# Three block orders written out, a norm centred by its weights, weight splits at the end of the front: one change to a four-layer vision kernel

**Profiler page.** The page is one execution under the profiler, slowest core; times in us unless marked ns, Lnnn a source line. Parts: engine busy times, 40 slices in busy tenths (PEclk is TensorE's granted clock), DMA queues, the critical chain, the costliest instruction groups (busy, mean ns, idle before and its releaser), DMA issues.

```text
span 311.7 us, 7162 instructions; the slowest of 8 cores (304.3 to 311.7 us)
## 1 busy us (share of the span) xinstructions
PE 240.2 (77%) x2762; PEld 175.8 (56%) x2762; DVE 198.0 (64%) x601; ACT 166.9 (54%) x272; POOL 90.0 (29%) x98
## 2 busy tenths in 40 slices
PE   0374866969998967758897985788679899799793
PEld 0021333547667534333796783676359878687682
DVE  0020345749779999994726787796575744866775
ACT  1010121769877999989736654527245545446351
POOL 7000022258389842693020452010202000001010
PEclk9999999999999997977955897555558999999899
DMA  6999999920100483200313000000000000000000
GB/s 139 245 241 247 237 249 237 221 58 4 28 12 23 110 277 87 66 0 2 137 34 106 2 1 2 1 0 0 0 3 0 2 0 1 3 0 2 0 7 13
DMA packets 11537, 21.78 MB, mean 70 GB/s; under 512 B 7264, under 2 KB 8560, under 8 KB 10352
## 3 DMA queue, kind: packets, MB, share of 16 engines
q1 hardware_dynamic: 11216, 21.27, 27.5%
q10 hardware_dynamic: 288, 0.07, 0.1%
HBM read 19.88 MB, written 0.39 MB: 65 GB/s over the span
## 4 chain that ended last, share of the span: by engine, by line
PE 33%; DVE 26%; issue 7%; ACT 6%; POOL 4%; POOLq 0%; DVEq 0%; ACTq 0%
PE PS L1393 9%; DVE BIG L1070 5%; PE PS L1382 5%; DVE XT L1070 4%; PE PS L1126 3%; PE PS L497 2%; DVE HO L1436 2%; ACT XT L1105 2%; PE PS L1140 1%; ACT BIG L1411 1%; DVE XS L546 1%; PE PS L670 1%; DVE BIG L484 1%; PE PS L1169 1%; DVE BIG L466 1%
## 5 line engine op out<-in xcount | busy, mean ns | idle before, releaser
L1393 PE MATMUL PS<-p_w,BIG 128*128 128x128 f32 x352 | 62.0, 305 | 6.4 <-ACT BIG L1411 2.3
L1393 PEld LDWEIGHTS PS<-p_w,BIG 128*128 128x128 f32 x352 | 52.3, 212 | 10.9 <-ACT BIG L1411 8.0
L1411 ACT ACTIVATE BIG<-PS,p_b 128x256 f32<-128x256 f32 x88 | 40.2, 473 | 31.4 <-PE PS L1382 30.5
L1382 PE MATMUL PS<-XS,WSPLIT 128*128 128x256 f32 x176 | 43.6, 347 | 2.2 <-DVE XS L546 2.2
L1105 ACT ACTIVATE BIG<-BIG 128x1408 f32<-128x1408 f32 (+3 forms) x22 | 34.7, 1596 | 7.0 <-DVE BIG L1070 7.0
L1105 ACT ACTIVATE XT<-XT 128x1408 f32<-128x1408 f32 (+3 forms) x22 | 34.5, 1598 | 1.2 <-DVE XT L1070 1.1
L1382 PEld LDWEIGHTS PS<-XS,WSPLIT 128*128 128x128 f32 x176 | 29.7, 219 | 5.2 <-DVE XS L546 2.2
L1070 DVE TENSOR_TENSOR BIG<-p_w,PS 128x1024 f32<-128x1024 f32 (+4 forms) x32 | 32.2, 1046 | 0.4 <-PE PS L1126 0.4
L1070 DVE TENSOR_TENSOR XT<-p_w,PS 128x1024 f32<-128x1024 f32 (+4 forms) x29 | 30.0, 1075 | 2.2 <-PE PS L1126 2.2
L877 PE MATMUL PS<-IMAGES,p_rowmap 112*32 112x448 f32 x112 | 16.5, 718 | 17.5 <-DMA IMAGES<-in_x 17.5
L1070 POOL TENSOR_TENSOR XT<-p_w,WORK 128x640 f32<-128x640 f32 (+3 forms) x15 | 22.4, 1499 | 15.9 <-PE PS L1126 15.9
(11 more groups left out here) (255 smaller groups left out, 415.8 us busy)
## 6 DMA issues: line engine op xcount, KB each, us to landing
IMAGES<-in_x SPq DMA_DIRECT2D x7, 1568.0 KB, 22.3
p_w<-in_w SPq DMA_DIRECT2D x2, 1024.0 KB, 4.8
...
```

Of the source, the lines that this page charges most:

```text
L1382: ins = nc.tensor.matmul(PS[:, ZBANKS[k % 3], 0:2 * GC], w1_part(n, low, c), XS[:, g, :], start=low == 0, stop=low == 1)
L1393: ins = nc.tensor.matmul(PS[:, YBANKS[Y_OF[k] % 2], block(j, P)], HB[:, k % 3, block(TI * (j % 2) + j // 2, P)], down_weights(n, c), start ...
L1411: nc.scalar.activation(HB[:, k % 3, :], PS[:, ZBANKS[k % 3], 0:2 * GC], GELU[n], bias=w[f"b1_{n}"][:, c:c + 1]).then_inc(s_hact, 1)
```

**Timings so far.**

| What | us |
|---|---|
| Device time, median of 3 runs | 312.79 |
| Lowest and highest run | 312.23, 314.18 |
| Profiled execution: span of the slowest core, first to last instruction | 311.7 |
| Spans of all 8 cores in it | 304.3 to 311.7 |
| Median over the profiled span (what lies around it) | 1.1 |
| PE busy (2762 matmuls) | 240.2 |
| DVE busy | 198.0 |
| ACT busy | 166.9 |
| POOL busy | 90.0 |

**Task.**

```
h = tokens(x, W, b)                      # two-level Haar maps of 64 images, resized to 8x8, 64 tokens of 64 features
h = h + attn0(layernorm(h))              # scores(t,i) = sum_e sigmoid(u_i + q_t + c_t)_e * w0_e, causal; c from a running sum
h = h + ffn0(layernorm(h))               # experts chosen per image by the mean over its tokens
h = h + attn1(layernorm(h)); h = h + ffn1(layernorm(h))
h = h + attn2(layernorm(h)); h = h + ffn2(layernorm(h))
h = h + attn3(layernorm(h)); h = h + ffn3(layernorm(h))

layernorm(x) = (x - mean(x)) / sqrt(var(x) + 1e-5)     # over the 64 features
```

**Modification.**

**The order.** `front_plan` and its tables go. Each engine gets a string of steps that it runs in that order: `FRONT_PE`, `FRONT_ACT`, `FRONT_DVE`, `FRONT_POOL`. Banks are a table (`FRONT_BANKS`). Names on PE: R, Y, Z rows, transposes, maps of round u; F, X, U, Q features, turned tokens and sums, keys, queries of quarter q; G an item's scores; S, T, A turned scores, token part, attention of a quarter; M image means; B bias products (four parts); O `setup_aw_pe` and `own_pe` of quarters 0 to 2. On DVE and ACT: rc, yc, zc the three copies; add, sq, red, sc the first norm; xc, uc, qs the copies of sums, keys, queries; e and d half 0 and half 1 of an item (p is half 0 on POOL); g the sigmoid; mask, stk, hin, asq, ared, own, asc, mean the attention and second norm. A step may stand on another engine than before: keys of quarters 0 to 2 (uc), the sums of quarter 3 (xc3), the turned scores of quarters 1 and 2 (stk) and the scalings of quarters 2 and 3 (sc) are on DVE now; POOL has half 0 of 35 items instead of 27.

**The second norm.** The attention's token part uses the centred table `TOKWC` and bias `TOKBC`, and the values `XAK` are centred already. So the sum L1224 (after: L1158) is the centred `h`, and `ln_head` goes. Squares and scalings read `H`. The mean that this core's own tokens still need comes from 16 small matmuls (`token_means_pe`) and three DVE instructions (`add_own_means`).

**Splits.** ACT's and DVE's splits stand at the end of the front (`wa0`, `wa1`, `wd0`, `wd1`): all eight experts and `setup_dve` are now ahead of `pooled_dve`.

**SP.** Image 7 is issued ahead of `keys(0)`, and the late weights ahead of `keys(2)` and `keys(3)`.

The core of the diff (the orders as the strings have them, cut):

```diff
-        def ln_head(v, S, i, g, src, st, mid=None, n=TJ):
...
+        def token_means_pe(pe):
+            for q in range(NQ):
+                for r in range(4):
+                    ins = nc.tensor.matmul(PS[32 * r:32 * r + 32, 0, 64 + 8 * q:72 + 8 * q], ZS[:, q, r, :, :].rearrange("p h i -> p (h i)"),
+                                           TOKSUM[:, 0:8], start=True, stop=True)
+            ins.then_inc(s_mean, 1)
...
-        ITEM_WAIT = (4, 0, 0, 0, 1, 0, 0, 0, 0, 0, 0, 0, 0, 1, 0, 0, 0, 0, 1, 0, 0, 0, 0, 0, 4, 0, 7, 4, 0, 0, 0, 0, 0, 0, 0, 0,
...
+        FRONT_PE = ("R0 Y0 R1 Z0 Y1 Z1 F0 R2 Y2 X0 R3 U0 Y3 Z2 Z3 F1 Q0 R4 Y4 X1 R5 U1 Q1 G0 Y5 G1 Z4 G2 Z5 G3 F2 G4 S0 "
...
+                    "G39 G40 G41 G42 A2 G43 B2 S3 T3 A3 M1 O0 M2 M3 B3")
...
+                    "asq3 mean1 wa0 mean2 mean3 wa1 aw0")
...
+                    "ared2 own2 hin3 ared3 own3 asc3 wd0 wd1")
...
+                    "p23 p24 p25 p26 p27 p28 p30 p31 p32 p33 p34 arstd0 p36 p37 p38 p40 p41 p42 arstd1 arstd2 arstd3")
...
+        def tokens_below_pe(pe, q):
+            x = ring.claim(pe, ("at", 0, q), [(ln1["centred"], q + 1)])
+            tokens_pe(x, q, TOKWC.rearrange("p s e -> p (s e)"), False)
...
+        def last_splits_dve(v):
+            setup_b1_dve(v)
+            for e in range(4, 8):
+                split_expert_of_2(v, e)
+            setup_dve(v)
+
+        def attended_dve(v, q):
             v.wait_ge(s_att, q + 1)
             nc.vector.tensor_tensor(HQ[q], PS[:, bank_of(("at", 0, q)), :].rearrange("p (s e) -> p s e", s=8),
-                                    w["tokb"][:, :].unsqueeze(1).broadcast_to([P, 8, D]), ALU.add).then_inc(s_hin, 1)
...
-            ln_head(v, ln1, q, q, HQ[q], LNS, XQ[q], n=QJ)
...
+                                    TOKBC.unsqueeze(1).broadcast_to([P, 8, D]), ALU.add).then_inc(ln1["centred"], 1)
...
             keys(0)
-            image(7)
-            for q in range(1, NQ):
-                keys(q)
+            keys(1)
             for name in late:
                 sp.dma_start(w[name][:], a[name]).then_inc(s_late, 16)
+            keys(2)
+            keys(3)
...
-                if SPLIT_FROM[2] <= t < SPLIT_FROM[2] + 5:
-                    split_expert_of_2(v, 3 + t - SPLIT_FROM[2])
-                if t == SPLIT_FROM[2] + 5:
-                    setup_dve(v)
```

More of the change, by code:

```diff
@@ new lines, in steps, with engine_of @@
+        def steps(order):
+            for name in order.split():
+                i = name.rstrip("0123456789")
+                yield i, int(name[len(i):] or 0)
+        def engine_of(kind, count):
+            return ["ACT" if (kind, i) in set(steps(FRONT_ACT)) else "DVE" for i in range(count)]
+        POOL_HALF = [("p", x) in set(steps(FRONT_POOL)) for x in range(len(ITEMS))]
+        POOLED = [sum(POOL_HALF[:x + 1]) for x in range(len(ITEMS))]
+        ROWS_ON, YT_ON, ZS_ON = engine_of("rc", UN), engine_of("yc", UN), engine_of("zc", UN)
@@ L846, in build @@
+        for kind, of in FRONT_BANKS.items():
+            for i, b in enumerate(of):
+                BANKS[kind, 0, i] = (b, b + 1) if kind == "xic" else (b,)
         BANKS["base", 0, 0] = (5,)
-        BANKS["own", 0, 0] = [(b,) for b in (2, 3, 4) if b not in FRONT_BANKS["xm", 0, NQ - 1] + FRONT_BANKS["at", 0, NQ - 1]][0]
+        SPLIT_FROM = (9, 4)
         s_img = [sem(f"images_loaded_{i}") for i in range(4)]
@@ L852, in build @@
         s_yt = sem("rows_transposed")
-        ln0, ln1 = ({x: sem(f"ln{n}_{x}") for x in ("sum", "centred", "squared", "var", "rstd", "out")} for n in (0, 1))
+        ln0, ln1 = ({x: sem(f"ln{n}_{x}") for x in ("centred", "squared", "var", "rstd", "out")} for n in (0, 1))
         s_key = [sem(f"keys_moved_{q}") for q in range(NQ)]
@@ L1213, in attend_dve @@
             for half in range(2):
-                rows, keys = slice(4 * half, 4 * half + 4), keys_of(q, half)
+                rows, keys, ni = slice(4 * half, 4 * half + 4), keys_of(q, half), 16 * (q + 1)
                 ins = nc.vector.tensor_tensor(SS[:, rows, 0:keys], score_half(q, half), MASK[:, rows, 64 - ni:64 - ni + keys], ALU.mult)
             ins.then_inc(s_ss, 1)
-            if q == NQ - 1:
-                split_weights_dve(v, 0)
-                split_weights_dve(v, 1)
-                for e in range(0, 3):
-                    split_expert_of_2(v, e)
@@ new lines, in front_dve @@
+        def front_dve(v):
+            for kind, i in steps(FRONT_DVE):
+                if kind == "rc":
+                    rows_copy(v, nc.vector.tensor_copy, i)
+                elif kind == "yc":
+                    turned_copy(v, nc.vector.tensor_copy, i)
+                elif kind == "zc":
+                    maps_copy(v, nc.vector.tensor_copy, i)
+                elif kind == "centre":
+                    centre_dve(v)
+                elif kind == "add":
+                    centred_dve(v, i)
+                elif kind == "red":
+                    ln_var(v, ln0, i, i, SQUARES, LNS, n=QJ)
+                elif kind == "sc":
+                    ln_scale(v, ln0, i, i, XQ[i], LNS, XQ[i], n=QJ)
+                elif kind == "xc":
+                    sums_copy(v, nc.vector.tensor_copy, i)
+                elif kind == "uc":
+                    keys_dve(v, i)
+                elif kind == "qs":
+                    queries_copy(v, nc.vector.tensor_copy, i)
+                elif kind in "ed":
+                    gate_dve(v, i, "ed".index(kind))
+                elif kind == "mask":
+                    masked_dve(v, i)
+                elif kind == "stk":
+                    scores_copy(v, nc.vector.tensor_copy, i)
+                elif kind == "hin":
+                    attended_dve(v, i)
+                elif kind == "own":
+                    own_dve_of(v, i)
+                elif kind == "ared":
+                    ln_var(v, ln1, i, i, SQUARES if i == NQ - 1 else SQ1, LNS, n=QJ)
+                elif kind == "asc":
+                    last_scale_dve(v)
+                elif kind == "wd" and i == 0:
+                    first_splits_dve(v)
+                elif kind == "wd":
+                    last_splits_dve(v)
@@ L1346, in front_sp @@
             load(scoring, s_scoring)
[L1347 removed]
+            for u in range(4, UN):
                 image(u)
             keys(0)
[L1350 to L1352 removed]
+            keys(1)
             for name in late:
                 sp.dma_start(w[name][:], a[name]).then_inc(s_late, 16)
+            keys(2)
+            keys(3)
             sp.wait_ge(s_gate, len(ITEMS))
```

417 lines of the change are left out of this document (165 added, 252 removed), and 5 rows, old and new, of tables (FRONT_DVE, FRONT_PE).

**After the run.** The kernel now needs 3.1% less time.

The changed kernel took 304.70 us (median of 4 runs, 303.10 to 306.18), beside 313.49 us for the kernel before in the same set: a ratio of 0.969, 95% interval 0.9645 to 0.9733. I had said 300.4 us, 12.4 us less than before; it is 8.8 us less.

A forecast was written before the change was run, and what follows sets the result against it. No engine was full for long in the gates, with ACT idling before 90 us. Last sigmoid's end -15.7 us, end of front +3.2, block stage 0: 312.8 - 12.4 = 300.4 us, range 294 to 309.

The forecast's parts named there:

- main case: Whole kernel: the front gains 8 to 16 us, for a time of 297 to 305 us; chance 0.68.
- First sigmoid at 48 to 51 us: Start of the gates on ACT: a sign in the changed profile, against 54.84 us before.
- At 92%, 80 us of PE take 87 us and T comes at 45 + 87 = 132: Gates: PE, fullest engine, runs at 92%; T, the last sigmoid's end, comes 15.7 us earlier than 147.68.
- ACT or PE over 90% busy from 60 us: Gates: a sign that one of these engines is over 90% busy from 60 us to the last sigmoid's end.
- POOL's wait of 10.5 us for scores: Gates: a sign that POOL's waits for scores in the 896-element halves get shorter than the 10.5 us before.
- I cost it at nothing: SP's new order, image 7 ahead of quarter 0's keys and late weights ahead of keys 2 and 3: 0 us.
- End, 19.2 us: From the last sigmoid's end (T) to the first router's first DVE instruction (P): 19.2 us for 16.0, costing 3.2.
- The head's 1.5 us there are hidden behind PE: End of the front: the shorter norm of quarter 3 saves 1.5 us on DVE, which gains nothing behind PE.
- Block stage at nothing (bounds 0 and -1): After the router's start: DVE is rid of 3.3 us of splits, but PE was busier, so 0 us gained.
- The head on DVE: Second norm's head: dropping it for three quarters, 0.69 and 0.77 us each, takes 4.4 us off DVE in the gates.
- PE at 1.2 GHz in the gates: Gates, slower rival: half of PE's 80 us at half clock adds 22 us, time 322 us; chance 0.06.
- Same fill: Gates, rival: PE filled at 81% as before, last sigmoid's end at 144 us, time 312.4 us; chance 0.17.

The follow-up runs named there:

- image7_held: The changed kernel with image 7 held on SP until 8 sigmoids are done and the late weights until 12: 297.68 us, 0.946 of the kernel before.
- head_last: The changed kernel with the sum L1158 made three times for quarter 3 alone, each waiting for the one before: 307.72 us, 0.975 of the kernel before.

**Why the prediction was right and wrong.**

- **Direction and range: right.** 304.7 lies within 294 to 309, in the main case.
- **First sigmoid at 48 to 51 us: right on the profiled core**, 48.36, and by the step that I gave: on every core it stands right behind round 4's matmuls and their copy. But I left round 4 where it was. It came earlier as well (its matmuls started at 38.3 to 46.8 us on the eight cores), so the first sigmoid is 7.3 us earlier in the mean and not 4.5, and outside 48 to 51 on six cores.
- **"At 92%, 80 us of PE take 87 us and T comes at 45 + 87 = 132": wrong for this kernel by 6 us, for a reason outside the sum.** PE lost 4.89 us where its program was loaded beside the images' traffic. With image 7 out of the way T is 131.45 on the core where it comes last. The busy times worked out were near: from 45 to 132 us, image7_held's core 3 has PE 75.4, DVE 72.7, ACT 74.6, POOL 59.4 us, where I had 80, 71.6, 75 and 62.8. So the sums of DVE, ACT and POOL stand within 3.5 us. PE had 5 us less to do than I thought and was filled at 75.4 / 87 = 87%, not 92%; the two misses cancel in the 132, which is luck. I had also put ACT's fill on PE, as the fullest engine. From 90 us on it is ACT that is: 46.09 of 50 us (92%) in the changed kernel, where PE has 42.89 (86%). The sign "ACT or PE over 90% busy from 60 us" failed with the stall (ACT 66.03 of the 78.2 us from 60 to T, 84%); POOL's wait of 10.5 us for scores did go (2.1 us at most for a form of 896 elements).
- **"I cost it at nothing" (SP's new order): nearly right for what I named, and blind to what mattered.** Holding the late weights gave nothing. But I asked only when keys 2 arrive, not what else waits for a full DMA queue. Two stops of PE "<-issue" of 1.2 and 1.7 us were in the profile before at 62 and 65 us, and I hadn't asked what decides their length. This term, put at nothing, is the one that failed: the images were still loading when PE got there. The written order brings PE to that point 3.5 to 8 us earlier (cores 7 and 0), into the traffic. How much is due to that and how much to SP's new order was not run apart.
- **End, 19.2 us: the number right on the profiled core (18.8), the chain wrong.** I had M3 on PE and behind it 3.6 us of copy, wa1, last low part and mix weights. On seven cores P - T was 16.9 to 17.2 us, near the bottom of my 16.8 to 20.0, and DVE's own row of work set it, not PE. Core 7 came near my figure by luck: DVE waited for B3 there, which I hadn't named. "The head's 1.5 us there are hidden behind PE" was wrong: head_last put 1.2 us of them back. The 3.2 us for 24 of own_pe at full clock were a slip; 4.64 / 1.55 is 3.0, and they took 2.89.
- **Block stage at nothing (bounds 0 and -1): the sign of the bound right, the size too small.** It is 2.0 us shorter from P on by the profiled cores, 1.2 us by the means over eight. 142.2 for 143.4 us from the first expert step on puts 1.2 us on the splits.
- **The head on DVE was under-priced.** I took 4.4 us off DVE's load in the gates and nothing at the end. Putting its time back costs 7.5 us in the changed kernel, where the whole change brings 9; PE's slower clock at the end has a part in it. In the kernel before, with its other waits, it needn't be worth as much; that wasn't run. How much of the rest is the written order's was not measured by itself.
- **Rivals.** "PE at 1.2 GHz in the gates" didn't come: the clock was 0.89 before 90 us and 1.00 after. "Same fill" was nearer by its result than by its cause: PE is busy for 37.78 + 42.89 = 80.7 of the 95 us from 45 to 140 us, 85%, but because of one stall, not of the turns that engines take.

Sum of the misses on the profiled cores: T 6.2 us short, the end 0.4 us better, the block stage 2.0 us better: 3.8 us, and the predicted 12.4 becomes the 8.7 measured there, within rounding.
